# A state-space layer with a gated feed-forward: the last chunk's feed-forward tiles computed beside its own scan, and the sum over units shared out anew in the chunk before

## What was changed

The feed-forward tiles of chunk 3 leave the slots 48 to 62 and are computed in the even slots 66 to 80, in the PSUM bank `p_s0`, where chunk 2's output tiles are accumulated in turn. They stay in SBUF, in buffers that are free by then, and their SiLU runs behind the last slot. In chunk 2, TensorE sums five units instead of three and VectorE adds three, at the start of the next slot; `POOL_U` of chunk 2 goes from 6 to 5. The quarters of output tiles are dealt out otherwise, and in chunk 3 the last two operations of an output tile (`rest`) run behind unit 2 instead of unit 6.

```diff
--- before.py
+++ after.py
@@ -49,8 +49,8 @@
 
 
 
-PE_U = (2, 3, 3, 8)
-DV_U = (2, 2, 2, 4)
+PE_U = (2, 3, 5, 8)
+DV_U = (2, 2, 3, 4)
 ADD_U = tuple(NU - u for u in PE_U)
 POOL_U = tuple(NU - u for u in DV_U)
 SAVE_U = tuple(u if c % HALVES < HALVES - 1 else 0 for c, u in enumerate(POOL_U))
@@ -92,15 +92,20 @@
 
 def has_f(t):
 
-    return MT < t < 2 * MT or 2 * MT <= t < XT and t % 2 == 0
+
+    return MT < t < 2 * MT or (2 * MT <= t < 3 * MT or XT < t < TAIL) and t % 2 == 0
 
 
 def n_f(t):
-    return t - MT + 1 if t < 2 * MT else MT + (t - 2 * MT) // 2 + 1
+    if t < 2 * MT:
+        return t - MT + 1
+    return MT + (t - 2 * MT) // 2 + 1 if t < XT else MT + OT + (t - XT) // 2
 
 
 def f_of(t):
-    return (t % 2, (t - MT) // 2) if t < 2 * MT else (t // MT, t % MT // 2)
+    if t < 2 * MT:
+        return t % 2, (t - MT) // 2
+    return (t // MT, t % MT // 2) if t < XT else (NC - 1, (t - XT) // 2 - 1)
 
 
 def lagged(t):
@@ -114,11 +119,11 @@
 
 
 def n_f_of(c, i):
-    return 2 * i + c + 1 if c < 2 else n_f(MT * c + 2 * i)
+    return 2 * i + c + 1 if c < 2 else MT + OT * (c - 2) + i + 1
 
 
 def n_wf(t):
-    return (t - MT) // 2 + 1
+    return (t - MT) // 2 + 1 if t < XT else 2 * OT + (t - XT) // 2
 
 
 def tail_out(t):
@@ -130,8 +135,26 @@
 
 def adds(gs, q):
 
+
     c = gs // MT
-    return [(u, n) for u in range(PE_U[c], NU) for n in range(U) if u + (2 if u < POOL_U[c] else 1) == q]
+    if gs < 0:
+        return []
+    at = lambda u: NU + u // (NU - 1) if own_adds(gs) else u + (2 if u < POOL_U[c] else 1)
+    return [(u, n) for u in range(PE_U[c], NU) for n in range(U) if at(u) == q]
+
+
+def own_adds(gs):
+    c = gs // MT
+    return PE_U[c] == POOL_U[c] < NU
+
+
+def late_gate(gs):
+
+    if gs < 0:
+        return -1
+    return 1 if own_adds(gs) else 0
+
+
 
 
 def build(nc, x, xt, w_in, w_x, w_s, w_g, w_o, w_f, a_w, lime, lime_t, b8, ident, blk, out):
@@ -198,7 +221,13 @@
             return lnt[t % 2]
 
         def p_f(t):
-            return p_s0 if t == MT else p_s1
+            return p_s0 if t == MT or t > XT else p_s1
+
+        def f_late(i):
+
+            if i < 4:
+                return wx[:, i // 2, i % 2 * T:(i % 2 + 1) * T]
+            return (uo[:, 0, :], uo[:, 1, :], xc[:], sgo[:])[i - 4]
 
         acc_banks = (ps[0], p_s1, p_ss)
         tail_banks = (p_z, p_s0, ps[5], ps[6], p_y, p_z)
@@ -352,9 +381,10 @@
 
             def load_rest(no):
                 sp.wait_ge(st_o, 16 * no)
-                sp.wait_ge(st_g, 16 * n_f_of(no // OT, no % OT))
                 sp.dma_start(xo[:], xt[no // OT, no % OT]).then_inc(ld_r, 16)
-                sp.dma_start(go[:], g_d[no // OT, no % OT]).then_inc(ld_r, 16)
+                if no < LAST:
+                    sp.wait_ge(st_g, 16 * n_f_of(no // OT, no % OT))
+                    sp.dma_start(go[:], g_d[no // OT, no % OT]).then_inc(ld_r, 16)
 
             def x_stores(gx):
                 sp.wait_ge(act_u, gx + 1)
@@ -467,10 +497,15 @@
                     sp.dma_start(wf[:], w_f[0]).then_inc(ld_f, 16)
                     load_g(MT)
                     load_g(MT + 1)
-                if has_f(t) and (t % 2 == 1 or t >= 2 * MT) and n_f(t) < n_f(XT - 2):
+                if has_f(t) and t < XT and (t % 2 == 1 or t >= 2 * MT):
                     sp.wait_ge(pe_f, n_f(t))
                     sp.wait_ge(act_fc, n_f(t))
                     i = (f_of(t)[1] + 1) % OT
+                    sp.dma_start(wf[:], w_f[i]).then_inc(ld_f, 16)
+                if XT < t - 1 < TAIL - 1 and has_f(t - 1):
+                    sp.wait_ge(pe_f, n_f(t - 1))
+                    sp.wait_ge(act_fc, n_f(t - 1))
+                    i = f_of(t - 1)[1] + 1
                     sp.dma_start(wf[:], w_f[i]).then_inc(ld_f, 16)
                 if t % MT == MT - 1 and MT < t < XT - 1:
                     sp.wait_ge(pe_g, t - MT + 1)
@@ -661,6 +696,8 @@
                         pe.wait_ge(s_zero, 1)
                         pe.wait_ge(ld_zp, 16 * 2)
                         pe.wait_ge(act_sg0, 1)
+                    elif t > XT:
+                        pe.wait_ge(dve_o, (t - OLAG) // 2 + 1)
                     else:
                         pe.wait_ge(act_sg, t - MT)
                 for k in range(KH // 2 * part, KH // 2 * (part + 1)):
@@ -711,11 +748,14 @@
                         pe.wait_ge(act_sg0, MT)
                     elif no < LAST:
                         pe.wait_ge(dve_o, no)
+                        if no > LAST - OT:
+                            pe.wait_ge(act_fc, n_f(OLAG + 2 * no - 1))
                     elif i == LAST:
                         pe.wait_ge(dve_dt, XT)
                         pe.wait_ge(act_nd, XT)
                     elif i == LAST + 1:
                         pe.wait_ge(dve_o, LAST)
+                        pe.wait_ge(act_fc, n_f(TAIL - 1))
                     elif i < LAST + 4:
                         pe.wait_ge(dve_m, n_mult(XT - 1, NU - 1, U - 1))
                     elif i == LAST + 4:
@@ -777,6 +817,8 @@
                         gate_part(t, 0)
                     if rows:
                         mean_squares(t // MT - 1)
+                    if t > 3 * MT:
+                        quarter(no, 2 * j)
                     sums(gs, 0 if t >= 2 * MT else 1)
                     if has_f(t):
                         feed_forward(t, 1)
@@ -796,31 +838,52 @@
                         gate_part(t, 1)
                     if t == 2 * MT - 1:
                         gate0(t)
-                    if t >= OLAG and j == 0:
-                        quarter(no, 0)
-                        quarter(no, 1)
-                    if t >= OLAG and (j == 1) == (no % OT == 0):
-                        quarter(no, 2)
-                    if t >= OLAG and j == 1:
-                        quarter(no, 3)
+                    if t > 3 * MT:
+                        quarter(no, 2 * j + 1)
+                        sums(gs, 3)
+                        sums(gs, 4)
+                    elif t >= OLAG:
+                        if j == 0:
+                            quarter(no, 0)
+                            quarter(no, 1)
+                        if (j == 1) == (no % OT == 0):
+                            quarter(no, 2)
+                        if j == 1:
+                            quarter(no, 3)
                 elif t == XT:
                     rows_of(t - 1)
+                    quarter(no, 2)
+                    mean_squares(t // MT - 1)
                     quarter(no, 3)
-                    mean_squares(t // MT - 1)
-                    sums(gs, 0)
-                    sums(gs, 1)
                     z_of(t - MT)
-                    sums(gs, 2)
+                    for q in range(PE_U[2]):
+                        sums(gs, q)
                 elif t < TAIL:
                     if t < TAIL - 1:
                         z_of(t - MT)
-                    quarter(no, 2 * j)
-                    sums(gs, 0)
-                    if t > XT + 1:
+                    if j == 0:
+                        quarter(no, 0)
+                        sums(gs, 0)
+                        if t > XT + 1:
+                            accumulate(t - XT - 2)
+                        sums(gs, 1)
+                        quarter(no, 1)
+                        sums(gs, 2)
+                        sums(gs, 3)
+                        if no % OT > 0:
+                            quarter(no, 2)
+                    else:
+                        if no % OT == 0:
+                            quarter(no, 2)
+                        quarter(no, 3)
+                        sums(gs, 0)
                         accumulate(t - XT - 2)
-                    sums(gs, 1)
-                    quarter(no, 2 * j + 1)
-                    for q in range(2, NU):
+                        sums(gs, 1)
+                        feed_forward(t, 0)
+                        sums(gs, 2)
+                        feed_forward(t, 1)
+                        sums(gs, 3)
+                    for q in range(4, NU):
                         if t == TAIL - 1 and q == NU - 2:
                             quarter(LAST, 0)
                         sums(gs, q)
@@ -900,12 +963,21 @@
                 f(uo[:, t % 2, :], xc[:], ACT.Silu).then_inc(act_u, 1)
 
             def f_to(t):
+                if t > XT:
+                    return f_late(f_of(t)[1])
                 return xo[:] if t == MT else fo[:]
 
             def f_copy(t):
                 act.wait_ge(pe_f, n_f(t))
                 act.wait_ge(ld_f, 16 * n_wf(t))
-                if t > LAG:
+                if t > XT:
+                    act.wait_ge(pe_x, XT)
+                    act.wait_ge(pe_ss, XT)
+                    act.wait_ge(act_u, XT)
+                    act.wait_ge(st_u[0], 16 * XT // 2)
+                    act.wait_ge(st_u[1], 16 * XT // 2)
+                    act.wait_ge(st_sg, 16 * (XT - MT))
+                elif t > LAG:
                     act.wait_ge(st_g, 16 * (n_f(t) - 1))
```

(37 more changed lines are left out.)

## What the kernel has to compute

```python
xn = layernorm(x)
# branch 1: selective scan
x1, gate = split(xn @ W_in.T)                   # 2048 wide each
u = silu(conv4(x1))                             # causal, 4 taps
ts, B, C = (rms(r) for r in split(u @ W_x.T))   # 64, 16, 16
dt = softplus(ts @ W_dt.T + b_dt)
state = state * exp(dt * A) + (dt * u) * B      # 16 states for each inner feature
y = (sum over states(state * C) + u * D) * silu(gate)
s = y @ W_out.T
# branch 2: feed-forward with a routed low-rank part
z = xn @ A
H = xn @ W.T + b
g = silu(H + ((z * p_mix) @ Bmat) * scaling)    # p_mix from an 8-way router over pairs of tokens
out = x + s * g
```

## Baseline

| what | value |
|---|---|
| median of 3 runs | 2396.47 us (2391.56 to 2397.45) |
| profiled execution, its own time | 2394.66 us |
| its span in the trace | 2392.6 us |
| busy over the span: PE, DVE, ACT, POOL | 93%, 88%, 54%, 84% |
| 1500 to 1600 us (chunk 2): PE, DVE, POOL busy | 96.31, 93.42, 96.16 us |
| 1600 to 1700 us (chunk 2): PE, DVE, POOL busy | 95.70, 96.80, 95.14 us |
| 1700 to 1800 us (chunk 2): PE, DVE, POOL busy | 94.41, 93.13, 96.05 us |
| 2000 to 2200 us (chunk 3): PE, DVE, POOL busy | 179.08, 193.30, 198.09 us |
| eight gate products in a row, from 1783.57 us: start to start of the next group | 6.86 us |

### Its profile

The page is one execution under the profiler, slowest core; times in us unless marked ns, Lnnn a source line. Parts: engine busy times, 40 slices in busy tenths (PEclk is TensorE's granted clock), DMA queues, the critical chain, the costliest instruction groups (busy, mean ns, idle before and its releaser), DMA issues.

```text
span 2392.6 us, 19758 instructions
## 1 busy us (share of the span) xinstructions
PE 2230.6 (93%) x5404; PEld 983.5 (41%) x5404; DVE 2097.2 (88%) x2547; ACT 1296.9 (54%) x2306; POOL 2004.6 (84%) x870
## 2 busy tenths in 40 slices
PE   8999999999999899999999899999997699898999
PEld 5553444444443344444443344444443233333344
DVE  4424899999998999999999999999999999999971
ACT  5655466556655655566556655565556444444520
POOL 0004799999998999999999999999999999999960
PEclk9999999999999999999999999999998799999999
DMA  4436233323336633333337532333224522222234
GB/s 163 161 122 245 71 112 106 102 77 112 97 105 227 228 121 105 120 121 128 102 106 253 217 128 104 122 120 120 100 81 165 200 73 67 67 66 74 76 129 155
DMA packets 142973, 301.85 MB, mean 126 GB/s; under 512 B 14288, under 2 KB 45264, under 8 KB 138768
## 3 DMA queue, kind: packets, MB, share of 16 engines
q1 hardware_dynamic: 142864, 300.59, 37.0%
HBM read 228.97 MB, written 71.43 MB: 126 GB/s over the span
## 4 chain that ended last, share of the span: by engine, by line
DVE 34%; PE 21%; POOL 20%; issue 12%; ACT 11%; DMA 1%; DVEq 0%; SPq 0%; ACTq 0%; POOLq 0%
POOL hb L1365 13%; DVE hb L1219 11%; DVE da L1219 10%; POOL hb L1377 7%; PE ps L586 6%; DVE ps L1248 6%; ACT da L979 5%; PE ps L686 4%; DVE hb L1236 3%; PE da L586 2%; PE ps L727 2%; PE ps L667 2%; DVE xc L1188 1%; PE ps L548 1%; PE da L727 1%
## 5 line engine op out<-in xcount | busy, mean ns | idle before, releaser
L1365 POOL TENSOR_TENSOR hb<-dtu,bb 128x1024 f32<-128x1024 f32 x512 | 1194.7, 2361 | 37.3 <-DVE dtu L1204 37.3
L979 ACT ACTIVATE da<-ndt,aex 128x512 f32<-128x512 f32 x1024 | 682.4, 686 | 864.0 <-DVE hb L1236 604.1
L1377 POOL TENSOR_TENSOR hb<-hb,cb 128x1024 f32<-128x1024 f32 x352 | 829.9, 2361 | 97.7 <-ACT states L986 73.8
L686 PE MATMUL ps<-hb,idt 128*128 128x512 f32 x1024 | 486.5, 611 | 73.8 <-DVE hb L1236 37.4
L1219 DVE TENSOR_TENSOR_SCAN hb<-da,hb 128x512 f32<-128x512 f32 x384 | 454.4, 1210 | 28.0 <-ACT da L979 23.4
L1219 DVE TENSOR_TENSOR_SCAN hb<-da,states,hb 128x512 f32<-128x512 f32 x320 | 392.3, 1268 | 15.2 <-ACT da L979 14.4
L727 PE MATMUL ps<-yb,wo 128*128 128x512 f32 x858 | 382.8, 596 | 12.9 <-DVE xo L1273 12.9
L1248 DVE TENSOR_TENSOR ps<-ps,hb 128x512 f32<-128x512 f32 x512 | 348.1, 680 | 38.0 <-PE ps L686 28.9
L586 PE MATMUL ps<-xn,wg 128*128 128x512 f32 x768 | 342.4, 595 | 6.9 <-ACT fo L910 6.9
L586 PE MATMUL ps<-xn,wx 128*128 128x512 f32 x768 | 337.7, 592 | 0.0
L686 PEld LDWEIGHTS ps<-hb,idt 128*128 128x128 f32 x1024 | 189.8, 192 | 349.3 <-issue 202.2
(11 more groups left out here) (138 smaller groups left out, 1745.3 us busy)
## 6 DMA issues: line engine op xcount, KB each, us to landing
wx<-w_in SPq DMA_DIRECT2D x64, 512.0 KB, 4.1
wo<-w_o SPq DMA_DIRECT2D x58, 512.0 KB, 3.6
wg<-w_g SPq DMA_DIRECT2D x48, 512.0 KB, 3.6
u_d<-uo SPq DMA_DIRECT2D x64, 256.0 KB, 2.0
ui<-u_d SPq DMA_DIRECT2D x64, 256.0 KB, 3.2
bb<-bc_d SPq DMA_DIRECT2D x16, 1024.0 KB, 8.3
cb<-bc_d SPq DMA_DIRECT2D x16, 1024.0 KB, 6.3
sgi<-sg_d SPq DMA_DIRECT2D x64, 256.0 KB, 3.6
```

The lines of the kernel that those rows point to most:

```text
L686: ins = mm(p_y, idt[:], hb[:, q, n, :], start=(q == 0 and n == 0), stop=(q == PE_U[c] - 1 and n == U - 1))
L979: f(da[:, n, :], ndt[:, gs % 2, :], ACT.Exp, scale=aex[:, gs % 2, k:k + 1]).then_inc(act_da, 1)
L1365: nc.gpsimd.tensor_tensor(hb[:, q], w, bb[:, q * U:(q + 1) * U, :], ALU.mult).then_inc(pool_b, 1)
L1377: nc.gpsimd.tensor_tensor(hb[:, q], hb[:, q], cb[:, q * U:(q + 1) * U, :], ALU.mult).then_inc(pool_c, 1)
```

## Expected

Chunk 2 was taken as a near tie of GpSimd, TensorE and VectorE, chunk 3 as bound by GpSimd. 2396.5 - 25 + 3 + 42 gave about 2416 us, taken as 2414 for idle time won back; range 2392 to 2432.

## On the chip

The edit cost 1.2% of the run time.

The changed kernel takes 2423.70 us (median of four runs, 2423.20 to 2426.36), the kernel before 2396.14 us: a ratio of 1.0119, 95% interval 1.0104 to 1.0134. It is slower by 28 us. The profiled execution's span is 2421.4 us against 2392.6 us.

A forecast was written before the change was run, and what follows sets the result against it.

The forecast's parts named there:

- Chunk 2: Chunk 2, three engines nearly tied: slots fall from 33.6 to about 32 us, 25 us gained over 15.5 slots.
- Seven stalls of VectorE at the gate load: Every second slot of chunk 3: VectorE stands 7 us for the late gate load, GpSimd idles about 6 us; 42 us lost.
- TensorE's added products in chunk 3: Chunk 3 slots: TensorE's 28 products become 32.5 (28 us), nearly tied with GpSimd's 28.3 us; 3 us lost over the chunk.
- The end behind the last scan: Behind the last scan: TensorE has as many products as before, so no change.
- one way to a faster kernel: Early loads halve each chunk 3 stall and chunk 2 reaches 31.3 us: about 2382 us; faster by over 0.3% given 0.15.

## Afterwards

### Why the prediction was right

It said slower, 2414 us with a range of 2392 to 2432 us; 2423.7 us was measured.

The main cause is the one it named. In each even slot of chunk 3 (the last quarter of the tokens) but the last, VectorE comes to the output tile's last two operations behind unit 2, while SyncE, whose list is in order, has issued their loads only after TensorE's three accumulating products. VectorE waited seven times for the gate load, 54.5 us in all, and those slots grew by 52.1 us. With the two loads issued at the end of the slot before, and nothing else altered, the changed kernel took 2373.1 us instead of 2423.7 us: 50.6 us. That run is also 22 us faster than the kernel before (2395.4 us beside it), which is what the rest of the change is worth.

Term by term:

- **Chunk 2, said -25 us.** Measured -24.7 us over the chunk's slots with the boundaries on either side. It was right that three engines were nearly tied and that the slot would stop near 32 us: it went from 33.9 to 32.4 us, while a GpSimd product less alone would have allowed 2.4 us. GpSimd idled 21.1 us between 1500 and 1800 us, against 12.6 us before, and VectorE was busy 97% against 93 to 97% before. The chain of work that ended last ran over GpSimd's two products for 38% of this stretch before, and after for half of it over VectorE's lines. This points to VectorE as the engine that then bounded the stretch, with TensorE (95 to 97% busy) close behind; no run separates the two.
- **Seven stalls of VectorE at the gate load, 6 us of each in the sum, said 42 us.** The count was right, the size too small. The waits were 7.8 us on average, the first and longest 9.7 us, and the slots grew by 7.4 us on average (52.1 us over seven). The forecast counted only GpSimd's idle time, less than VectorE's 7 us, and took another 2 us off the whole for recovery between the stalls. GpSimd did idle less (6.38 us in the slot shown, to VectorE's 7.55 us), but nothing was recovered: the odd slots took 27.5 us before and after. This term is 10 us too small, about the distance from 2414 to 2423.7 us.
- **TensorE's added products in chunk 3 in a near tie with GpSimd, said 3 us.** With the stalls away, TensorE is busy 99.9% of the time in chunk 3 (199.74 of 200 us) and the 14 slots cost 1.0 us more than before. The price sits in one place that was not foreseen: the last slot now holds a feed-forward tile besides the quarter of a later output tile that it held before, and VectorE waited 7.07 us for TensorE's sum at its end instead of 3.24 us; it took 31.4 us instead of 27.0 us, in the changed kernel as with early loads. The sum of 5 us is close to the 3 us said, the place is not.
- **The end behind the last scan, said unchanged.** 70.9 us against 71.2 us.

The prediction named one way to a faster kernel, that the loads come early enough for half of each stall to vanish. It would have needed SyncE to issue the loads earlier; nothing in the change did that.

What the reading of the diff did not see is why the operations had been moved ahead at all. With the loads early but the operations behind unit 4, the kernel took 2414.2 us, 41 us more than behind unit 2. By the waits in its trace, TensorE's feed-forward products wait for the bank that the operations empty, ScalarE's copy waits for those products, and VectorE's scans for the exponentials behind that copy. With the loads late and the operations behind unit 4, VectorE's own waits for the load came to 8.0 us in all and the kernel still took 2428.6 us. So of the two places the one behind unit 2 is the better, and the fault of the change is that a consumer was moved ahead without its loads. Moving the consumer alone, in the kernel before, cost 58.8 us (2454.2 against 2395.4 us), there with the tile's last quarter on TensorE as the last to arrive.

Of the load's own duration: the Trainium skill, in "DMA: Bandwidth & Descriptors", section "Anatomy of one DMA — SWDGE (gpsimd) path", gives a fixed part of about 2.0 us and bytes over 436 GB/s for the rest. That is an estimate of 2.6 us for 256 KB, and for another issue path than SyncE's; the trace has 3.1 and 3.5 us (medians of the two loads in chunk 3), and 4.2 and 4.6 us where they are issued early, right behind a load of weights twice their size. So the measured ones are the ones to plan with. The same page's "Rules for kernel authors" advises to issue a DMA early and wait on its semaphore late. The change kept the issue and moved the wait ahead, and the 50.6 us agree with that advice.

### What to carry to other kernels

When an operation is moved ahead in one engine's list, look up the issue time of every load that it waits for, and what the issuing queue waits for just before it; the distance between the old turn and the landing is all the room there is. Where lists are nearly full, as here, a stall can be paid anew in each slot and not be won back in the next one: seven waits of 54.5 us cost 50.6 us. A wait can be moved without being shortened: taken from VectorE's turn at the gate it reappeared on TensorE, ScalarE and VectorE again, so judge a cure by the slot's length and not by the wait that has gone.

### What was not expected of the hardware

TensorE ran at 99.9% busy over 200 us (465 MATMUL records) at a granted clock of 1.00 with its list that full, while VectorE and GpSimd kept 97% and 99%. With stalls in between it lost more than the pause: in the changed kernel it stood 4.69 us before the feed-forward products, and the eight records then took 6.18 us instead of 3.60 us. The granted clock in that stretch (first line) and in the 10 us behind it (second line):

```profile
2015.00:2023.00 8.00, 7.67 (x12) 3.33 (x13) 8.00 (x10) 3.20 (x5) 5.38 (x3) 0.66 0.00 2
2023.00:2033.00 10.00, 10.00 (x25) 4.44 (x24) 9.67 (x12) 3.33 (x6) 10.00 (x5) 1.00 0.00 0
```

0.66 is a mean over a part at 1.2 GHz and a part at 2.4 GHz: from 2015 to 2019 us the granted clock was 0.50, the lower level, and TensorE had been busy for only 0.64 us of the 5 us before. The seven slots grew by 7.4 us each on average, less than VectorE's waits of 7.8 us, so this loss of 2.6 us did not show in their length. No run here shows what it would cost where TensorE bounds.
